# Graph update kernel, one core: half of the round-1 search units move to round 2, degree products go to row groups, n and z stay in PSUM, ScalarE issues the stores

## The chip, the core and the metric

The kernel runs on one core of a Trainium2 chip. The metric is the device time in microseconds (us) of one execution. Its engines are TensorE (PE in the rows, its weight loads PEld), VectorE (DVE), ScalarE (ACT), GpSimd (POOL) and SyncE (SP); each takes its own list of instructions in order, and semaphores order one engine's work against another's. ACTq, POOLq and SPq are the engines' instruction queues, from which DMAs are issued.

## What is computed

For 100000 nodes of 128 features and 25000 edges sorted by destination, two rounds of a gated update (GRU), and then a layer norm of x plus the result.

```python
deg = segment_sum(ones, dst); has_msg = (deg > 0)[:, None]
for t in range(2):
    m = concat([h[src], h[dst]], -1) @ W_msg[t].T + b_msg[t]
    agg = segment_sum(m, dst)
    gi = agg @ W_ih[t].T + b_ih[t];  gh = h @ W_hh[t].T + b_hh[t]
    r = sigmoid(ir + hr); z = sigmoid(iz + hz)
    n = tanh(inn + r * hn)
    h = where(has_msg, (1 - z) * n + z * h, h)
return layernorm(x + h)
```

## The kernel before

Only nodes that are the destination of an edge change. The edges are handled in 49 blocks (`NB`) of 512 edges (four tiles of 128), once in each round, so there are 98 steps: step g is block g in round 1 for g below 49, and block g - 49 in round 2 after that. In each step

- GpSimd gathers rows by indirect DMAs, one for each tile: in round 1 four of sources and four of destinations (L445), in round 2 four of sources from the table of updated rows (L445) and, eight blocks later, four scatters of finished rows to the output (L477). Buffers of gathered rows form rings of four.
- TensorE transposes the rows into psS and psD (L558, L567), then computes the gates (`gates`, L581 to L605): nine products of 128x512 in fp32, each recorded as two matmuls, and three small ones of six rows in bf16, `WB` times `degl` (L589, L592, L595), that add the degree times the bias of the message. psR collects r, psN the product for n, psI the input part of n, psZ z.
- VectorE runs the segment sums as a scan along the edges (`scan_src`, L977), multiplies by the degree (`times_deg`, L989), and does the element-wise steps: `reset_h` (L995), `add_input` (L1001), `h_minus_n` (L1008), `update` (L1015, L1019).
- ScalarE does the sigmoids (L745, L752) and the tanh (L757). In round 1 it also copies psD to hT (`evac_h`, L739) and the new rows from psH (`evac_rows`, L763).

Beside this chain a second job streams the whole of x through SBUF for the layer norm of rows that no edge touches: 98 pieces, two in nearly every step up to step 52. SyncE loads a piece (`ln_load`, L347) into one of eight buffers, VectorE takes its statistics (L881), and after each four pieces computes their coefficients in a chain of twelve small instructions (`ln_roots`, L1024 to L1038), ScalarE applies them in eight instructions of 128x128 (`ln_apply`, L771), and SyncE stores the piece (`ln_store`, L352). A load waits for the store of the piece that had the buffer before.

A third job, the search, finds where the updated row of each source lies. It goes in units of three tiles: ScalarE marks (`mark_above`, L785), TensorE multiplies (`find_rows`, twelve products of 129 columns, L633) into psV, ScalarE sums signs one step later (`sum_signs`, L793), and VectorE copies a column (`take_base`, L1074). After every fourth unit VectorE turns twelve tiles' results into row numbers (`place`, seven small instructions). 24 units lie in round 1, in steps 10 to 45, two steps of each three (`UNIT_STEP`); the other 42 lie one in each step of round 2 from step 49 on.

The order on each engine is written by hand. VectorE's step b begins with the update of step b - 1, the scan and the degree product of step b + 1 and the search; then statistics of the stream stand between `reset_h`, `add_input` and `h_minus_n`, and the coefficients at the end. ScalarE's step b in round 1 is: copy of psD for b + 1, four applies, sigmoid of r, search, six applies, tanh, four applies, sigmoid of z, rows of b - 1, the last two applies. SyncE's step b stores the rows of b - 2, loads the rows of ones and degrees for b + 2 (`same_load`, `deg_load`, `degl_load`), spills gathered rows, loads the search's row, and then alternates loads and stores of the stream.

Two waits matter for the change. TensorE may start psI for step g once `npre_done` says that `add_input` of g - 1 has read it, and psZ once `z_ready` says that the sigmoid of g - 1 has.

## Time and profile before

| | us |
|---|---|
| median of 3 runs | 1113.35 (1113.03 to 1113.45) |
| the profiled execution, whole | 1111.45 |
| its span, first to last instruction | 1109.7 |
| TensorE busy | 1037.3 (93%) |
| VectorE busy | 866.7 (78%) |
| ScalarE busy | 763.0 (69%) |
| GpSimd busy | 790.9 (71%) |

Times in rows count from the start of the span. A step is taken to begin at its first gate product (L581). Round 1's steps run from 21.4 to 557, round 2's from 581 to 1074. In a row of the timeline the columns are start, duration, engine, line, operation, output and inputs, shapes, and in brackets the idle time of the engine before it and what ended it. DMA-issuing instructions are not counted as busy on SyncE and ScalarE, but are on GpSimd's indirect ones.

### The profile page before, as it was taken

The page shows a single profiled execution, that of the slowest core. Times are in us where ns is not written, and L with a number is a line of the kernel's source. Part 1 is how long each engine was busy: PE and PEld are TensorE (multiplying, and loading weights), DVE is VectorE, ACT ScalarE, POOL GpSimd, SP SyncE. Part 2 cuts the span into 40 slices and gives each one's busy share as a digit, 9 for nine tenths or more (in the row PEclk, how much of TensorE's full clock was granted, in tenths as well). Part 3 has the DMA queues.
Part 4 walks back from the last instruction along what each step waited for, and adds up shares of the span by engine and source line. Part 5 has one row for each costly group of instructions (what it writes and reads, how often), then busy time and mean ns, then how long its engine had stood idle before and what let it go on. Part 6 is the DMA issues. An engine that isn't in the chain of part 4 may idle for free.

```text
span 1109.7 us, 15479 instructions
## 1 busy us (share of the span) xinstructions
PE 1037.3 (93%) x3895; PEld 503.4 (45%) x3895; DVE 866.7 (78%) x2172; ACT 763.0 (69%) x1904; POOL 790.9 (71%) x791
## 2 busy tenths in 40 slices
PE   4899999999999999999959899999999999999990
PEld 2444454445454454544424444444544454454440
DVE  4889988888878888788847887777877877878862
ACT  1396887999988999889957765555556555554331
POOL 6777777777777777775027377777777777777775
PEclk9899999999999999999979999999999999999995
DMA  6799899999999999999867544344334434333310
GB/s 208 240 313 362 286 311 340 314 375 347 318 341 320 362 348 337 323 331 349 294 225 226 168 125 114 115 128 120 116 119 122 116 118 126 117 112 100 104 53 30
DMA packets 125229, 246.04 MB, mean 222 GB/s; under 512 B 25742, under 2 KB 62521, under 8 KB 125140
## 3 DMA queue, kind: packets, MB, share of 16 engines
q1 hardware_dynamic: 96820, 193.47, 50.7%
q0 software_dynamic: 25088, 49.87, 15.3%
q10 hardware_dynamic: 3232, 1.72, 0.6%
q8 instruction: 32, 0.52, 0.2%
q14 instruction: 57, 0.47, 0.1%
HBM read 143.64 MB, written 102.88 MB: 222 GB/s over the span
## 4 chain that ended last, share of the span: by engine, by line
PE 50%; ACT 20%; DVE 18%; issue 7%; DMA 3%; POOL 1%; SPq 1%; ACTq 0%; DVEq 0%; POOLq 0%
ACT lnbuf L771 11%; PE psN L598 5%; DVE st L881 4%; PE psI L599 4%; PE psI L600 4%; PE psR L581 4%; PE psR L583 4%; PE psZ L603 4%; PE psR L585 4%; PE psZ L605 4%; PE psZ L604 4%; PE psV L633 2%; PE psS L558 2%; ACT psV L793 2%; PE psH L619 2%
## 5 line engine op out<-in xcount | busy, mean ns | idle before, releaser
L771 ACT ACTIVATE lnbuf<-lnbuf,small 128x128 f32<-128x128 f32 (+1 forms) x784 | 321.7, 488 | 13.8 <-DVE small L1038 13.7
L445 POOL DMA_INDIRECT srcbuf<-h_rows,pos x196 | 193.1, 985 | 113.2 <-DMA h_rows<-rows 53.7
L477 POOL DMA_INDIRECT out_rows<-h,idx x196 | 201.1, 1026 | 75.6 <-issue 52.5
L445 POOL DMA_INDIRECT dstbuf<-in_x,idx x192 | 194.8, 1015 | 58.5 <-issue 57.0
L445 POOL DMA_INDIRECT srcbuf<-in_x,idx x192 | 192.5, 1003 | 60.0 <-issue 57.0
L757 ACT ACTIVATE rn<-rn,bias 128x512 f32<-128x512 f32 x98 | 70.7, 722 | 127.6 <-DVE rn L1001 127.2
L881 DVE BATCH_NORM_STATS2 st<-lnbuf 128x6 f32<-128x256 f32 x392 | 148.1, 419 | 1.9 <-DMA lnbuf<-in_x 1.8
L745 ACT ACTIVATE rn<-psR,bias 128x512 f32<-128x512 f32 x98 | 66.7, 681 | 93.4 <-PE psR L589 78.1
L977 DVE TENSOR_TENSOR_SCAN aT<-same,aT,psS 128x512 f32<-128x512 bf16 x96 | 122.1, 1272 | 1.8 <-PE psS L558 1.8
L752 ACT ACTIVATE zz<-psZ,bias 128x512 f32<-128x512 f32 x98 | 66.5, 679 | 69.1 <-PE psZ L605 69.1
L1015 DVE TENSOR_TENSOR dd<-zz,dd 128x512 f32<-128x512 f32 x98 | 67.4, 688 | 55.0 <-ACT zz L752 54.9
L585 PE MATMUL psR<-dhT,WD 128*128 128x512 f32 x196 | 101.1, 598 | 4.4 <-DVE dhT L989 4.4
L599 PE MATMUL psI<-aT,WA 128*128 128x512 f32 x196 | 103.6, 611 | 0.0
L600 PE MATMUL psI<-dhT,WD 128*128 128x512 f32 x196 | 101.5, 599 | 0.0
L583 PE MATMUL psR<-aT,WA 128*128 128x512 f32 x196 | 100.8, 596 | 0.4 <-DVE aT L977 0.4
L605 PE MATMUL psZ<-dhT,WD 128*128 128x512 f32 x196 | 100.1, 592 | 0.0
L604 PE MATMUL psZ<-aT,WA 128*128 128x512 f32 x196 | 100.1, 592 | 0.0
L995 DVE SCALAR_TENSOR_TENSOR rn<-psN,bias,rn 128x512 f32<-128x512 f32 x98 | 72.9, 744 | 31.3 <-PE psN L598 30.3
L1001 DVE TENSOR_TENSOR rn<-rn,psI 128x512 f32<-128x512 f32 x98 | 66.5, 678 | 39.0 <-PE psI L600 38.2
L833 ACT ACTIVATE h<-h,f_small 128x128 f32<-128x128 f32 x196 | 80.1, 481 | 5.1 <-DVE f_small L1038 5.1
L785 ACT ACTIVATE above<-src_bc,edge_col 128x384 f16<-128x384 f32 (+1 forms) x132 | 73.3, 609 | 0.0
L558 PE MATMUL psS<-idw,srcbuf 128*128 128x128 f32 x392 | 59.6, 274 | 12.2 <-DMA srcbuf<-h_rows,pos 10.7
(189 smaller groups left out, 1827.2 us busy)
## 6 DMA issues: line engine op xcount, KB each, us to landing
lnbuf<-in_x SPq DMA_DIRECT2D x97, 512.0 KB, 7.4
out_rows<-lnbuf SPq DMA_DIRECT2D x97, 512.0 KB, 6.6
same<-rows_d SPq DMA_DIRECT2D x98, 128.0 KB
deg_rep<-deg_d SPq DMA_DIRECT2D x98, 128.0 KB
h_rows<-srcbuf SPq DMA_DIRECT2D x49, 256.0 KB
xd_spill<-dstbuf SPq DMA_DIRECT2D x49, 256.0 KB, 5.2
h_rows<-rows SPq DMA_DIRECT2D x49, 256.0 KB
dstbuf<-xd_spill SPq DMA_DIRECT2D x49, 256.0 KB, 2.7
```

The lines of the kernel that those rows point to most:

```text
L445: nc.gpsimd.indirect_dma_start(out=buf[:, tcol(t)], out_offset=None, in_=rows_of, in_offset=bass.IndirectOffsetOnAxis(ap=index(t), axis=0) ...
L477: nc.gpsimd.indirect_dma_start(out=out, out_offset=bass.IndirectOffsetOnAxis(ap=idx[:, 2, c:c + 1], axis=0), in_=h1[:, tcol(c)], in_offset ...
L558: last = nc.tensor.transpose(psS[:, tcol(t)], srcbuf[k][:, tcol(t)], ident)
L583: nc.tensor.matmul(psR[:, :], WA[t][:, r_], aT[v][:, :], start=False, stop=False)
L585: nc.tensor.matmul(psR[:, :], WD[t][:, r_], dhT[v][:, :], start=False, stop=False)
L599: nc.tensor.matmul(psI[:, :], WA[t][:, n_], aT[v][:, :], start=False, stop=False)
L600: nc.tensor.matmul(psI[:, :], WD[t][:, n_], dhT[v][:, :], start=False, stop=True).then_inc(i_done, 1)
L604: nc.tensor.matmul(psZ[:, :], WA[t][:, z_], aT[v][:, :], start=False, stop=False)
L605: nc.tensor.matmul(psZ[:, :], WD[t][:, z_], dhT[v][:, :], start=False, stop=True).then_inc(z_done, 1)
L771: last = nc.scalar.activation(lnbuf[s % LN_RING][0:n, r, :], lnbuf[s % LN_RING][0:n, r, :], ACT.Identity, bias=small[v][0:n, 4, c:c + 1], ...
L881: last = nc.vector.bn_stats(st[v][0:n, s % QUAD * (SUB // 2) + j, :], lnbuf[k][0:n, 2 * j:2 * j + 2, :].rearrange("p r f -> p f r"))
L977: nc.vector.tensor_tensor_scan(aT[v][:, :], same[v][:, :], psS[:, :], aT[1 - v][:, SLOTS - 1:SLOTS] if b >= 1 else 0.0, ALU.mult, ALU.add) ...
```

## The change

Five things change.

1. `UNITS_1` falls from 24 to 12: round 1 has twelve units of three tiles, one in each third step from step 12 to step 44. The other 160 tiles go as 40 units of four tiles, one in each step from 49 to 88. Three tiles of such a unit lie in psV, the fourth in psD. `place` still handles twelve tiles: after four small units, or after three of the larger.
2. The three degree products take their six rows from partitions 0, 32 and 64, with `degl` and `WB` held three times. They stand together behind the product for psN, which moves ahead of them. `degl_load` issues three DMAs of six rows instead of two of three.
3. tanh writes n to psI and the sigmoid of z writes to psZ, both in place of SBUF; `h_minus_n` and `update` read them there. So the waits ahead of psI and psZ become `updated` and `zd_done` of g - 1. The sigmoid of r waits for `tanh_done` instead of `updated`, the sigmoid of z no longer for `zd_done`.
4. `times_deg` in round 1 reads psD and not hT; the next transposes into psD wait for it.
5. The 98 stores of the stream are issued by ScalarE: a step's first piece behind its tanh, the rest near the start of the next step.

```diff
-UNITS_1 = 24
+UNITS_1 = 12
...
+GROUPS = 3
+BR = (GROUPS - 1) * 32 + 6
...
+    UNIT_TILES = [range(u * UNIT, (u + 1) * UNIT) for u in range(UNITS_1)]
+    UNIT_TILES += [range(t, t + TILES) for t in range(UNITS_1 * UNIT, NT, TILES)]
+    UNITS = len(UNIT_TILES)
+    UNIT_STEP = [12 + u * 35 // UNITS_1 for u in range(UNITS_1)] + [NB + u for u in range(UNITS - UNITS_1)]
...
+        def group(i):
+            return slice(32 * i, 32 * i + 6)
...
+        def unit_bank(i):
+            return (psV, i) if i < UNIT else (psD, i - UNIT)
...
-                for r in (1, 2):
-                    sp.dma_start(degl[d][3 * (r - 1):3 * r, :],
-                                 rows_d[r:r + 1, cols(b)].broadcast_to([3, SLOTS])).then_inc(degl_in[d], 16)
+                for i in range(GROUPS):
+                    sp.dma_start(degl[d][32 * i:32 * i + 6, :],
+                                 bass.AP(rows_d.tensor, EP + b * SLOTS, [[EP, 2], [0, 3], [1, SLOTS]]))\
+                      .then_inc(degl_in[d], 16)
...
+                pe.wait_ge(degl_in[d], (g // 3 + 1) * 16 * GROUPS)
+                if b == 0:
+                    pe.wait_ge(w_ready, t + 1)
+                nc.tensor.matmul(psR[:, :], WB[t][group(0), r_], degl[d][group(0), :], start=False, stop=True).then_inc(r_done, 1)
+                if g >= 1:
+                    pe.wait_ge(updated, g)
+                nc.tensor.matmul(psI[:, :], WB[t][group(1), n_], degl[d][group(1), :], start=True, stop=False)
+                if g >= 1:
+                    pe.wait_ge(zd_done, g)
+                nc.tensor.matmul(psZ[:, :], WB[t][group(2), z_], degl[d][group(2), :], start=True, stop=False)
...
-                    act.wait_ge(updated, g)
+                    act.wait_ge(tanh_done, g)
...
-                nc.scalar.activation(rn[:, :], rn[:, :], ACT.Tanh, bias=bias[g // NB][:, 2:3]).then_inc(tanh_done, 1)
+                nc.scalar.activation(psI[:, :], rn[:, :], ACT.Tanh, bias=bias[g // NB][:, 2:3]).then_inc(tanh_done, 1)
...
+            def ln_store(g, first):
+                pieces = [s for s in range(SUBS) if APPLY_STEP[s] == g]
+                for s in pieces[0:1] if first else pieces[1:]:
+                    k = s % LN_RING
+                    act.wait_ge(ln_done, s + 1)
+                    nc.scalar.dma_start(sub_rows(out, s), lnbuf[k][0:sub_p(s)]).then_inc(ln_out[k], 16)
```

TensorE, the gates of a step in round 1, before (with the semaphores that each row waits for):

```order
L581 MATMUL psR<-hT,WH 128x512 [waits hT_ready,r_ready]
L583 MATMUL psR<-aT,WA 128x512 [waits scan_a]
L585 MATMUL psR<-dhT,WD 128x512 [waits scanned]
L589 MATMUL psR<-degl,WB 128x512 [waits degl_in2]
L592 MATMUL psI<-degl,WB 128x512 [waits npre_done]
L595 MATMUL psZ<-degl,WB 128x512 [waits z_ready]
L598 MATMUL psN<-hT,WH 128x512 [waits rh_done]
L599 MATMUL psI<-aT,WA 128x512
```

The same place in the changed kernel:

```order
L585 MATMUL psR<-hT,WH 128x512 [waits hT_ready,r_ready]
L587 MATMUL psR<-aT,WA 128x512 [waits scan_a]
L589 MATMUL psR<-dhT,WD 128x512 [waits scanned]
L592 MATMUL psN<-hT,WH 128x512 [waits rh_done]
L596 MATMUL psR<-degl,WB 128x512 [waits degl_in2]
L599 MATMUL psI<-degl,WB 128x512 [waits updated]
L602 MATMUL psZ<-degl,WB 128x512 [waits zd_done]
L603 MATMUL psI<-aT,WA 128x512
```

The product for psN has moved ahead of the three degree products, and the second of these now waits for the whole update of the step before.

ScalarE, from the search of one step of round 1 to the first applies of the next, before:

```order
L793 ACTIVATE psV,signs<-psV,srcq 128x128 x2
L771 ACTIVATE lnbuf<-lnbuf,small 128x128 x4
L771 ACTIVATE lnbuf<-lnbuf,small 128x128 [waits ln_coef]
L771 ACTIVATE lnbuf<-lnbuf,small 128x128
L757 ACTIVATE rn<-rn,bias 128x512 [waits npre_done]
L771 ACTIVATE lnbuf<-lnbuf,small 128x128 x4
L752 ACTIVATE zz<-psZ,bias 128x512 [waits zd_done,z_done]
L763 ACTIVATE rows<-psH 128x512 [waits rows_out0,back_done]
L771 ACTIVATE lnbuf<-lnbuf,small 128x128 x2
L739 ACTIVATE hT<-psD 128x512 [waits diff_done,z_done,dst_turned]
L771 ACTIVATE lnbuf<-lnbuf,small 128x128 [waits ln_coef]
```

The same place in the changed kernel:

```order
L774 ACTIVATE lnbuf<-lnbuf,small 128x128
L760 ACTIVATE psI<-rn,bias 128x512 [waits npre_done]
L785 DMA out_rows<-lnbuf 128x1024 [waits ln_done]
L774 ACTIVATE lnbuf<-lnbuf,small 128x128 x4
L755 ACTIVATE psZ<-psZ,bias 128x512 [waits z_done]
L766 ACTIVATE rows<-psH 128x512 [waits rows_out0,back_done]
L774 ACTIVATE lnbuf<-lnbuf,small 128x128 x2
L744 ACTIVATE hT<-psD 128x512 [waits diff_done,z_done,dst_turned]
L785 DMA out_rows<-lnbuf 128x1024 [waits ln_done]
L774 ACTIVATE lnbuf<-lnbuf,small 128x128 [waits ln_coef]
```

One store stands behind the tanh, one behind the copy of psD.

## Rows read from the trace of the kernel before

**Rows 1.** Busy time by engine in two stretches (length first, then PE, PEld, DVE, ACT, POOL, clock, DMA)

```profile
121.97:556.74 434.77, 424.52 (x1606) 208.85 (x1605) 361.53 (x891) 392.32 (x988) 306.09 (x303) 0.99 0.95 333
638.59:1007.00 368.41, 368.41 (x1474) 178.55 (x1473) 285.69 (x700) 208.48 (x541) 282.13 (x284) 1.00 0.41 119
```

**Rows 2.** Timeline of TensorE in round 1: first gate product of three steps

```profile
371.18 1.02 PE L581 MATMUL psR<-hT,WH 128*128 128x512 f32 x2
...
381.86 1.02 PE L581 MATMUL psR<-hT,WH 128*128 128x512 f32 x2
...
391.84 1.02 PE L581 MATMUL psR<-hT,WH 128*128 128x512 f32 x2
```

**Rows 3.** Timeline of ScalarE in round 1: the sigmoid of z in successive steps

```profile
75.48 0.67 ACT L752 ACTIVATE zz<-psZ,bias 128x512 f32<-128x512 f32 x1
...
85.31 0.67 ACT L752 ACTIVATE zz<-psZ,bias 128x512 f32<-128x512 f32 x1
...
362.88 0.67 ACT L752 ACTIVATE zz<-psZ,bias 128x512 f32<-128x512 f32 x1
...
372.76 0.67 ACT L752 ACTIVATE zz<-psZ,bias 128x512 f32<-128x512 f32 x1
...
384.04 0.68 ACT L752 ACTIVATE zz<-psZ,bias 128x512 f32<-128x512 f32 x1
...
394.90 0.67 ACT L752 ACTIVATE zz<-psZ,bias 128x512 f32<-128x512 f32 x1
...
405.65 0.67 ACT L752 ACTIVATE zz<-psZ,bias 128x512 f32<-128x512 f32 x1
...
417.77 0.67 ACT L752 ACTIVATE zz<-psZ,bias 128x512 f32<-128x512 f32 x1
```

**Rows 4.** Timeline of VectorE in round 1: first half of one update

```profile
375.20 0.68 DVE L1015 TENSOR_TENSOR dd<-zz,dd 128x512 f32<-128x512 f32 x1
```

**Rows 5.** Timeline at the end of round 1: GpSimd's last gather, TensorE's last turn

```profile
519.20 0.95 POOL L445 DMA_INDIRECT dstbuf<-in_x,idx  x1 [0.31 <-issue]
...
543.57 0.60 PE L558 MATMUL psS<-idw,srcbuf 128*128 128x128 f32 x4
```

**Rows 6.** Timeline of GpSimd in round 2

```profile
634.57 1.02 POOL L477 DMA_INDIRECT out_rows<-h,idx  x1 [13.75 <-DMA out_rows<-lnbuf]
...
801.60 1.02 POOL L477 DMA_INDIRECT out_rows<-h,idx  x1 [0.30 <-issue]
...
811.87 1.02 POOL L477 DMA_INDIRECT out_rows<-h,idx  x1 [0.30 <-issue]
...
1082.45 1.50 POOL L477 DMA_INDIRECT out_rows<-h,idx  x1 [1.25 <-issue]
...
1087.99 0.98 POOL L477 DMA_INDIRECT out_rows<-h,idx  x1 [1.01 <-ACT h L833]
```

**Rows 7.** Timeline of TensorE in round 2: degree products and the next product

```profile
805.20 0.39 PE L589 MATMUL psR<-degl,WB 6*128 6x512 bf16 x1
...
805.65 0.37 PE L595 MATMUL psZ<-degl,WB 6*128 6x512 bf16 x1
...
805.95 1.12 PE L598 MATMUL psN<-h,WH 128*128 128x512 f32 x2
```

**Rows 8.** The stores' line, engine op and count: durations in ns min/median/max, first and last start

```profile
L352 SPq DMA_DIRECT2D out_rows<-lnbuf x98: 337/338/1498, 50.8 to 630.8; - x98
```

**Rows 9.** Timeline at the start: a DMA that ScalarE issues, and ScalarE's activation

```profile
10.72 0.39 ACTq L712 DMA_DIRECT2D h<-in_L_gnn_W_ih  x1
10.72 0.49 ACT L727 ACTIVATE WH<-psR 128x384 f32<-128x384 f32 x1
```

**Rows 10.** Costliest groups of the page: tanh and sigmoid of r

```profile
L757 ACT ACTIVATE rn<-rn,bias 128x512 f32<-128x512 f32 x98 | 70.7, 722 | 127.6 <-DVE rn L1001 127.2
L745 ACT ACTIVATE rn<-psR,bias 128x512 f32<-128x512 f32 x98 | 66.7, 681 | 93.4 <-PE psR L589 78.1
```

**Rows 11.** Who waited for whom (us in total, times, longest): TensorE's weight load ahead of psZ

```profile
PEld psZ L595 <- ACT zz L752: 21.3, 24, 1.8
```

More of the change, by code:

```diff
@@ L95, in build @@
         rn = sb("rn", [P, SLOTS])
-        zz = sb("zz", [P, SLOTS])
         dd = sb("dd", [P, SLOTS])
         same = [sb(f"same{k}", [P, SLOTS], BF16) for k in range(2)]
-        degl = [sb(f"degl{k}", [6, SLOTS], BF16) for k in range(3)]
+        degl = [sb(f"degl{k}", [GROUPS * 32, SLOTS], BF16) for k in range(3)]
         deg_rep = [sb(f"deg_rep{k}", [P, SLOTS], U16) for k in range(2)]
@@ L105, in build @@
         WH = [sb(f"WH{t}", [P, 3 * P]) for t in range(2)]
-        WB = [sb(f"WB{t}", [6, 3 * P], BF16) for t in range(2)]
+        WB = [sb(f"WB{t}", [BR, 3 * P], BF16) for t in range(2)]
         bias = [sb(f"bias{t}", [P, 4]) for t in range(2)]
@@ L117, in build @@
         signs = sb("signs", [P, NT])
-        find = [sb(f"find{k}", [P, BATCH * UNIT]) for k in range(4)]
-        above = [sb(f"above{c}", [P, UNIT * P], F16) for c in range(2)]
-        src_bc = [sb(f"src_bc{k}", [P, UNIT * P]) for k in range(2)]
+        find = [sb(f"find{k}", [P, BATCH_TILES]) for k in range(4)]
+        above = [sb(f"above{c}", [P, TILES * P], F16) for c in range(2)]
+        src_bc = [sb(f"src_bc{k}", [P, TILES * P]) for k in range(2)]
         hi_tab = [sb(f"hi_tab{c}", [P, P + 1], F16) for c in range(2)]
@@ L156, in build @@
         wihT = [over_h1(2 * 3 * P).rearrange("p (c g) -> p c g", c=2) for _ in range(2)]
-        bm_rep = [over_h1(2 * 6).rearrange("p (c r) -> p c r", c=2) for _ in range(2)]
+        bm_rep = [over_h1(2 * BR).rearrange("p (c r) -> p c r", c=2) for _ in range(2)]
         bias_f = over_h1(3 * P)
@@ L347, in ln_load @@
                 sp.dma_start(lnbuf[k][0:sub_p(s)], sub_rows(x, s)).then_inc(ln_in[k], 16)
-            def ln_store(s):
-                k = s % LN_RING
-                sp.wait_ge(ln_done, s + 1)
-                sp.dma_start(sub_rows(out, s), lnbuf[k][0:sub_p(s)]).then_inc(ln_out[k], 16)
             def spill(b):
@@ L365, in stream @@
             def stream(g):
-                loads = [s for s in range(SUBS) if STAT_STEP[s] == g + 1]
-                stores = [s for s in range(SUBS) if APPLY_STEP[s] == g]
-                for n in range(max(len(loads), len(stores))):
-                    for s in loads[n:n + 1]:
+                for s in range(SUBS):
+                    if STAT_STEP[s] == g + 1:
                         ln_load(s)
-                    for s in stores[n:n + 1]:
-                        ln_store(s)
             def list_store(done, d, t):
@@ L749, in sigmoid_z @@
                 act.wait_ge(z_done, g + 1)
-                if g >= 1:
-                    act.wait_ge(zd_done, g)
-                nc.scalar.activation(zz[:, :], psZ[:, :], ACT.Sigmoid, bias=bias[g // NB][:, 1:2])\
+                nc.scalar.activation(psZ[:, :], psZ[:, :], ACT.Sigmoid, bias=bias[g // NB][:, 1:2])\
                   .then_inc(z_ready, 1)
@@ L818, in _ @@
                 tanh(b)
+                ln_store(b, True)
                 ln_apply(b, 10, 14)
@@ L940, in _ @@
             dve.wait_ge(consts, 2)
-            link(nc.vector.tensor_tensor(sel[0:6, 0:3], ident[0:6, 0:3], ident[0:6, 3:6], ALU.add))
+            for i in range(GROUPS):
+                one = ident[group(i), 32 * i:32 * i + 6]
+                last = nc.vector.tensor_tensor(sel[group(i), 0:3], one[:, 0:3], one[:, 3:6], ALU.add)
+            link(last)
             def gate_bias(t):
@@ L950, in bias_rows @@
                 if t == 1:
-                    take(bias_f[0:6, :], psV[0:6, 0:3 * P], n)
+                    take(bias_f[0:BR, :], psV[0:BR, 0:3 * P], n)
                 dve.wait_ge(w_taken, n)
```

81 lines of the change are left out of this document (41 added, 40 removed).

## The prediction

> **What bounds the kernel now.** I read the share of busy time first: TensorE 93%, which looks like the bound everywhere. It isn't, so I cut the trace at step starts [rows 1]. The second stretch holds 36 steps of round 2, from step 54 on: 368.41 us, 10.25 each, with TensorE busy throughout. The first holds 40 steps of round 1, 8 to 47: 434.77 us, 10.87 each, with ScalarE busy 90%, VectorE 83%, and the DMA engines 95%.
>
> What TensorE alone would need in round 1 is seen where it waits for nothing: 10.68 us for a step with a search unit and 9.98 for one without [rows 2], so 0.70 for a unit, 0.23 for a tile. 40 steps with 24 units come to 416; 19 us are lost to waits. The waits view names one: TensorE stood 24 times ahead of psZ for the sigmoid of z [rows 11]. So round 1 is paced by a loop between ScalarE and VectorE, and I read its period from sigmoid of z to sigmoid of z [rows 3]: 9.88 us in a step that only marks, 11.28 in one that marks and sums, 10.86 in one that only sums, 10.75 in one that marks but follows a step with coefficients (their chain delays the update: it starts 2.44 us after the sigmoid of z instead of about 0.7 [rows 3, 4]), and 12.12 in one that marks, sums and holds `place`. An early step without search took 9.83.
>
> Then the engine that nobody waits for, GpSimd. In round 2 eight transfers take 10.27 us (scatter to scatter [rows 6]), with 0.30 us between them, which is the issue alone. So GpSimd is as full as TensorE, from its restart at 634.57, where it had waited 13.75 us for the last stores of the stream, until the end: near the end it waits only 1.25 and 1.01 us, that is 1.7 us beyond the issue [rows 6]. Whatever makes TensorE faster in round 2 can't bring the end nearer than that, measured from the restart. In round 1 GpSimd ends its gathers at 520.15 and TensorE turns the last block at 543.57 [rows 5]: 23 us of room.
>
> **Part 1, the search.** Per three steps before: a mark-only step (9.88 or 10.75, mean 10.3), one with both (11.28), one with sums (10.86), and `place` in every second triple at 12.12 - 11.28 = 0.84, so 0.42: 32.9 us, or 10.95 a step, near the 10.87 measured. After: mark (10.3), sum (10.9), and one with neither. The last is 9.83 by the row; behind coefficients it is VectorE that is late, so I take the 10.75 of the marking step; mean 10.3. With 0.2 for `place`: 31.7. That saves 1.2 for each of 13 triples, 15.6 us, and leaves about 10.5 us a step. TensorE's own need there is 9.98 + 0.23 = 10.2 even if part 2 saves nothing, so it doesn't become the bound.
>
> Round 2 gets 36 tiles more, 36 x 0.23 = 8.3 us of TensorE, to be set against part 2. ScalarE and VectorE were busy 57% and 78% of that stretch [rows 1] and hide theirs.
>
> **Part 2, row groups.** The first and the last of the three degree products start at 805.20 and 805.65, and the next product at 805.95 [rows 7]. If they run at the same time, the two later ones vanish: 0.45 us a step at most, zero at least; I take 0.35 to 0.4, because none of the three depends on another. In round 2 that is 48 x 0.4 = 19 us against 8.3: TensorE needs 10.08 for a step instead of 10.25. But GpSimd needs 10.27. In round 1 it only makes TensorE wait longer. So this part brings nothing by itself; it pays for the moved tiles. The product for psN ahead of the three delays the sigmoid of r by one product (its two recorded matmuls last 1.02 us together [rows 2]); in round 1 that sigmoid comes late on ScalarE anyway.
>
> **Part 3, n and z in PSUM.** tanh from SBUF takes 722 ns, the sigmoid from PSUM 681 [rows 10]; the side written isn't shown. Bounds 0 and 0.04 us for each of two activations, as much for each of three VectorE operations; on the loop about 0.08 x 39 = 3 us. The Trainium skill ("ScalarE: Activation LUTs", What happens when an exp ACTIVATE runs) says that ScalarE writes PSUM with less latency than SBUF; the rows fit that for reading only, and the sum stays as it is.
>
> The price is in the waits. psI of step g now needs the whole update of g - 1, two VectorE operations of 0.68 [rows 4] behind the sigmoid. TensorE reaches that point about four products into a step (some 3.5 us, an estimate from [rows 2]), half a microsecond later than it reached psZ. So the sigmoid of z must come up to one microsecond earlier, and TensorE will stand there in nearly every step of round 1. Queued behind it are the products for n and z, then the turns. From the wait to the next step's start it has some 6 us of work, and back to the same wait 9.6 (10.3 with a unit). As the other loop takes 10.5, this one fits inside. Step 51 ends with three coefficient chains on VectorE, and there the wait stands ahead of more work than the one in `back` did; I put 2 us on TensorE for it, off the end's path.
>
> **Part 4, stores by ScalarE.** 72 in steps 9 to 47 at 0.34 us (at most 1.50) [rows 8]. A DMA that ScalarE issues runs beside its activation: both start at 10.72 [rows 9]. One store stands behind a tanh of 0.72 [rows 10], the other behind a copy of 512 columns of nearly that length, so the cover is there; if it were not, 72 x 0.34 = 24 us. I take 0.05 each, 3 us. SyncE no longer stands for finished pieces, but a store comes later than before by up to a tanh. At the end the last store stands behind the search of step 53 on ScalarE, so GpSimd's restart moves by 0 (if ScalarE's queue issues ahead of its activations) to about 3 us (the sums of three tiles cost 11.28 - 9.88 = 1.4 [rows 3], a fourth tile and the marks as much again); with the shorter steps before it, +1.
>
> **Sum.** Against the profiled execution's 1111.45: -15.6 (search) -3 (PSUM) +3 (stores) +1 (waits that don't quite fit) +1 (restart; round 2 otherwise as long as before) = -13.6, so 1098. The median lies 1.9 above: **1100 us**.
>
> **The rivals.**
> - *GpSimd's room is used up.* If the loop shrinks more than I think (each step at TensorE's 9.6 to 10.3), round 1 can save 21 us before TensorE waits for gathered rows [rows 5]: 1091.
> - *TensorE is the bound after all.* By its 93% the row groups save 98 x 0.45 = 44 us: 1069. Against it stand GpSimd's transfers [rows 6].
>
>   The Trainium skill ("TensorE: Matmul & The Clock Gate", Part 3: Packing small matmuls) has matmuls in distinct row groups run concurrently, some 4 ns apart. By that rule nearly the whole 0.45 is saved on TensorE, and if TensorE were the bound the time would be this rival's. No row of the kernel before shows two row groups.
> - *Round 1 hardly shrinks.* The DMA engines are 95% busy there [rows 1], the same bytes in less time make landings later, and a load waits for a store that now comes later; or waits at `updated` leave TensorE idle long enough that its clock falls. Half the gain gone: 1107.
> - *Nothing:* such losses take it all, or half of it and the row groups don't overlap: then TensorE needs 10.48 a step in round 2, 0.21 more than GpSimd, 8 us in 40 steps. 1113.
> - *Slower: ScalarE pays for its stores.* If an issue isn't hidden, because the wait for `ln_done` holds the instructions behind it, ScalarE's loop grows by 24 us where it is the pace. It decides from 0.24 us exposed for each store; at 0.34 the sum is about +8: 1121.
>
> **How the numbers follow.** Forecast 0.48 (1094 to 1105), GpSimd's room 0.08, TensorE everywhere 0.06, half the gain 0.16, nothing 0.06, slower 0.16. A measurement here tells about 0.2%, 2.2 us, from no change. Faster: 0.48 + 0.08 + 0.06 + 0.16 = 0.78; same 0.06; slower 0.16. The range from 1088 to 1114 leaves out the 44 us case and most of the slower one.
>
> **What would show it.** Right: 40 steps of round 1 at about 10.5 us, TensorE idle ahead of psI for `updated` in most of them; the three degree products within 0.1 us of each other; round 2 with GpSimd back to back at 10.27 and waiting for nothing at the end, while TensorE ends its last step some us earlier relative to that; stores beside a tanh. Wrong: applies that start later than the activation ahead of them ends (stores), VectorE waiting for `lnbuf` (DMA), or a round 2 shorter than before by over 3 us.

## The result, and the profile after

The changed kernel takes **1096.45 us** (median of 4 runs, 1096.02 to 1097.75) against 1113.19 (4 runs): a ratio of 0.985, 95% interval 0.9835 to 0.9869. The profiled execution took 1097.75, its span 1095.8; before it was 1111.45, so the profiles differ by 13.7. The medians differ by 16.7.

The page's busy times: TensorE has lost 26 us of work (1037.3 before), GpSimd 31 (790.9).

```profile
PE 1011.5 (92%) x3895; PEld 501.0 (46%) x3895; DVE 866.2 (79%) x2201; ACT 760.0 (69%) x1876; POOL 759.5 (69%) x791
```

The windows of the same steps as [rows 1], 8 to 47 and the 36 from step 54 on; then four short ones that are needed further down, three around step 22 and one in step 52. Columns as in [rows 1].

```profile
123.03:546.57 423.54, 406.29 (x1462) 200.30 (x1461) 353.24 (x853) 368.21 (x885) 281.36 (x299) 0.98 0.95 335
634.27:995.26 360.99, 360.99 (x1607) 182.75 (x1606) 289.12 (x753) 224.71 (x610) 276.31 (x279) 1.00 0.45 127
...
260.00:272.00 12.00, 12.00 (x40) 5.43 (x38) 9.59 (x30) 9.90 (x28) 9.03 (x10) 1.00 1.02 383
274.67:279.36 4.69, 4.69 (x8) 1.92 (x9) 4.69 (x10) 3.22 (x9) 3.67 (x4) 0.64 1.00 333
279.36:290.00 10.64, 10.64 (x37) 5.27 (x36) 8.39 (x17) 9.79 (x23) 8.00 (x9) 1.00 0.99 350
615.00:620.00 5.00, 5.00 (x11) 2.39 (x12) 4.19 (x13) 2.57 (x7) 0.00 (x0) 0.50 0.18 52
```

Round 1's 40 steps shrank from 434.77 to 423.54 us, 10.59 a step; the 36 of round 2 take 360.99, 10.03 a step. Then GpSimd, which answers to [rows 6]: its last gather ahead of the idle time, its restart, its last scatter.

```profile
610.36 0.94 POOL L448 DMA_INDIRECT srcbuf<-h_rows,pos  x1 [0.30 <-issue]
628.46 1.02 POOL L480 DMA_INDIRECT out_rows<-h,idx  x1 [17.16 <-DMA out_rows<-lnbuf]
...
1088.28 0.98 POOL L480 DMA_INDIRECT out_rows<-h,idx  x1 [0.30 <-issue]
```

The restart comes 6.1 us earlier than before (634.57), and the last scatter, 459.82 us on, 13.9 earlier (1102.15, 467.58 us after its restart). So less than half of the gain was made ahead of the restart. The other 7.8 us were won in round 2, where GpSimd was to be the floor.

Five marks make the table for all kernels below, in us of the profiled execution: the length of steps 8 to 47; the restart, where GpSimd's long idle time in step 52 or 53 ends; from there to the start of the last scatter (356 transfers); from the first gate product of step 97 to that last scatter ("tail"); and the mean of GpSimd's transfers in that stretch, from the durations that its rows print. The tail tells who is last. Where GpSimd waits for finished rows near the end, it is 28.0 to 28.2 (27.6 or 27.7 with scatters nine blocks behind); where it is longer, GpSimd is behind with transfers of its own. The marks are of one execution of each kernel, which can lie some us from the median: 3.9 below it in the kernel without row groups, 3.6 above it in the one with the stores on SyncE. The ratios go by runs of the kernel before that were made beside each kernel.

| kernel | median | ratio to before | steps 8-47 | restart | to last scatter | tail | mean transfer |
|---|---|---|---|---|---|---|---|
| before | 1113.19 | 1 | 434.8 | 634.6 | 467.6 | 28.04 | 1.004 |
| changed | 1096.45 | 0.985 | 423.5 | 628.5 | 459.8 | 29.59 | 0.990 |

### The profile page after: what moved, and what is told of

It reads as the page before. It is cut to its first block, busy times and chain, and to the rows that moved or that the text cites. A ratio compares the mean times of both kernels' runs of the same rounds, so it can differ in the third digit from the quotient of the medians.

```text
span 1095.8 us, 15439 instructions
## 1 busy us (share of the span) xinstructions
PE 1011.5 (92%) x3895; PEld 501.0 (46%) x3895; DVE 866.2 (79%) x2201; ACT 760.0 (69%) x1876; POOL 759.5 (69%) x791
## 4 chain that ended last, share of the span: by engine, by line
PE 61%; DVE 19%; ACT 11%; issue 5%; DMA 2%; POOL 1%; ACTq 0%; SPq 0%; DVEq 0%; POOLq 0%
PE psI L603 7%; PE psI L604 6%; PE psZ L607 5%; PE psR L585 5%; PE psR L587 5%; PE psR L589 5%; PE psZ L608 5%; PE psN L592 5%; PE psZ L609 5%; ACT lnbuf L774 5%; DVE st L897 4%; PE psV L638 3%; PE psS L561 3%; PE psH L623 3%; PE psR L596 2%
## 5 line engine op out<-in xcount | busy, mean ns | idle before, releaser
L448 POOL DMA_INDIRECT srcbuf<-h_rows,pos x196 | 190.4, 972 | 123.2 <-DMA h_rows<-rows 61.6
L480 POOL DMA_INDIRECT out_rows<-h,idx x196 | 196.7, 1003 | 76.5 <-issue 55.4
L448 POOL DMA_INDIRECT srcbuf<-in_x,idx x192 | 181.3, 944 | 66.5 <-issue 57.2
L448 POOL DMA_INDIRECT dstbuf<-in_x,idx x192 | 181.7, 946 | 58.5 <-issue 57.0
L760 ACT ACTIVATE psI<-rn,bias 128x512 f32<-128x512 f32 x98 | 67.7, 690 | 72.2 <-DVE rn L1022 70.8
L603 PE MATMUL psI<-aT,WA 128*128 128x512 f32 x196 | 115.9, 674 | 0.0
L755 ACT ACTIVATE psZ<-psZ,bias 128x512 f32<-128x512 f32 x98 | 63.4, 647 | 72.2 <-PE psZ L609 72.2
L1036 DVE TENSOR_TENSOR dd<-psZ,dd 128x512 f32<-128x512 f32 x98 | 67.3, 687 | 53.3 <-ACT psZ L755 53.3
L604 PE MATMUL psI<-dhT,WD 128*128 128x512 f32 x196 | 107.2, 630 | 0.0
L561 PE MATMUL psS<-idw,srcbuf 128*128 128x128 f32 x392 | 59.7, 275 | 12.5 <-DMA srcbuf<-h_rows,pos 11.1
L795 ACT ACTIVATE above<-src_bc,edge_col 128x512 f16<-128x512 f32 (+1 forms) x104 | 66.6, 696 | 0.0
```

What stands on the lines that cost most here:

```text
L448: nc.gpsimd.indirect_dma_start(out=buf[:, tcol(t)], out_offset=None, in_=rows_of, in_offset=bass.IndirectOffsetOnAxis(ap=index(t), axis=0) ...
L480: nc.gpsimd.indirect_dma_start(out=out, out_offset=bass.IndirectOffsetOnAxis(ap=idx[:, 2, c:c + 1], axis=0), in_=h1[:, tcol(c)], in_offset ...
L561: last = nc.tensor.transpose(psS[:, tcol(t)], srcbuf[k][:, tcol(t)], ident)
L603: nc.tensor.matmul(psI[:, :], WA[t][:, n_], aT[v][:, :], start=False, stop=False)
L604: nc.tensor.matmul(psI[:, :], WD[t][:, n_], dhT[v][:, :], start=False, stop=True).then_inc(i_done, 1)
```

## Experiments on the changed kernel: one part undone at a time

**Row groups undone.**

```diff
-nc.tensor.matmul(psI[:, :], WB[t][group(1), n_], degl[d][group(1), :], ...
+nc.tensor.matmul(psI[:, :], WB[t][group(0), n_], degl[d][group(0), :], ...
-nc.tensor.matmul(psZ[:, :], WB[t][group(2), z_], degl[d][group(2), :], ...
+nc.tensor.matmul(psZ[:, :], WB[t][group(0), z_], degl[d][group(0), :], ...
```

> The changed kernel, but with all three degree products of a step in the first row group (partitions 0 to 5), so that they go through TensorE one after the other again; order, waits, copies of the degree rows and all else as changed. The prediction's theory: the groups bring nothing by themselves, since round 1 goes at the pace of the ScalarE-VectorE loop and round 2 at GpSimd's: within 1.5 us of the changed kernel, 1095 to 1098. Rival, from the trace of the changed kernel: its steps without a search unit repeat at 9.56 us, a pace without jitter that looks like TensorE's own, and round 2 goes at 10.05 on TensorE: then each step that TensorE sets pays the 0.43 us that the groups save there, some 25 in round 1 and most of 48 in round 2: 11 to 25 us, 1107 to 1121.

Measured: 1117.57 us (5 runs), ratio 1.0040 (1.0022 to 1.0058). The groups are worth 21 us in this kernel, and without them it is slower than before the change. The steps of round 2 take 10.48 us instead of 10.05, and GpSimd waits for ScalarE's finished rows. Its timeline (waits in brackets), behind it TensorE's last step and the last scatter, 28.10 apart:

```profile
1073.93 0.98 POOL L480 DMA_INDIRECT out_rows<-h,idx  x1 [4.71 <-ACT h L846]
1083.04 0.98 POOL L480 DMA_INDIRECT out_rows<-h,idx  x1 [4.27 <-ACT h L846]
...
1076.07 1.02 PE L585 MATMUL psR<-h,WH 128*128 128x512 f32 x2
...
1104.17 0.98 POOL L480 DMA_INDIRECT out_rows<-h,idx  x1 [0.30 <-issue]
```

So TensorE sets round 2 there. The rival is right, with the loss of the profiled execution in round 2: restart to last scatter takes 477.1, while steps 8 to 47 are no longer than in the changed kernel (421.1). No pair of products took over 1.3 us in those steps, against 12 in the changed kernel. That execution took 1113.63, though; where the other 4 us of the median lie isn't shown.

**The search undone** (all units three tiles, 24 in round 1).

```diff
-UNITS_1 = 12
+UNITS_1 = 24
-UNIT_TILES += [range(t, t + TILES) for t in range(UNITS_1 * UNIT, NT, TILES)]
+UNIT_TILES += [range(t, min(NT, t + UNIT)) for t in range(UNITS_1 * UNIT, NT, UNIT)]
-UNIT_STEP = [12 + u * 35 // UNITS_1 ...
+UNIT_STEP = [10 + u * 37 // UNITS_1 ...
```

> The changed kernel with the search as it was before: 24 units of three tiles in round 1 and three-tile units in round 2 too; all else as changed. The prediction's theory (12 units fewer in round 1 at 0.7 us each, and 0.23 us more per step of round 2 that costs nothing): 8 to 15 us slower than the changed kernel, 1104 to 1112. Rival, that the gain came with PSUM, stores or groups: within 3 us of it, 1094 to 1099.

Measured: 1118.19 us (5 runs), ratio 1.0046 (1.0030 to 1.0062), 22 us slower than the changed kernel; above the range of the theory. Steps 8 to 47 take 439.7 (16.2 more), and the restart comes 15.8 later.

**The stores back on SyncE.**

On ScalarE four such calls go; on SyncE, in `stream(g)`, a store stands behind each load.

```diff
-                ln_store(b, True)
...
+                    for s in stores[n:n + 1]:
+                        ln_store(s)
```

> The changed kernel with the stores of the normalised pieces issued by SyncE again, each behind the load of the next piece. The prediction's theory (a store costs 0.05 us where ScalarE issues it, beside a tanh): 2 us faster to 1 us slower than the changed kernel, 1094 to 1098. Rival: GpSimd's round 2 became 7.8 us shorter than before because SyncE's queue lost its stores: then 5 to 9 us slower, 1101 to 1106, with GpSimd at 10.2 us a step again behind its restart.

Measured: 1104.23 us (4 runs), ratio 0.9916 (0.9898 to 0.9934), 7 us slower. The loss is the rival's, its place isn't. GpSimd's stretch stays at 459.7; it is round 1 that grows, by 10.0 us in steps 8 to 47. VectorE waits for the pieces it has to take statistics of. The group of L895 from this kernel's page (busy, mean ns, idle before):

```profile
L895 DVE BATCH_NORM_STATS2 st<-lnbuf 128x6 f32<-128x256 f32 x392 | 149.4, 420 | 9.4 <-DMA lnbuf<-in_x 8.9
```

and the same group of the changed kernel:

```profile
L897 DVE BATCH_NORM_STATS2 st<-lnbuf 128x6 f32<-128x256 f32 x392 | 148.0, 421 | 0.0
```

In SyncE's queue a load stands behind a store that waits for its scaling, so it starts late: the store of 311.11 us comes 2.9 us behind the end of the issue ahead of it (a load), and the next step's loads stand behind it. VectorE's waits for loads are 7.4 us in steps 8 to 47; the way from there to the 10.0 is argued, not shown.

**n and z back in SBUF, both rounds.**

```diff
-pe.wait_ge(updated, g)      (ahead of psI)
+pe.wait_ge(npre_done, g)
-pe.wait_ge(zd_done, g)      (ahead of psZ)
+pe.wait_ge(z_ready, g)
-nc.scalar.activation(psZ[:, :], psZ[:, :], ACT.Sigmoid, ...)
+nc.scalar.activation(zz[:, :], psZ[:, :], ACT.Sigmoid, ...)
-nc.scalar.activation(psI[:, :], rn[:, :], ACT.Tanh, ...)
+nc.scalar.activation(rn[:, :], rn[:, :], ACT.Tanh, ...)
```

> The changed kernel with n and z in SBUF again and the waits that go with it (the psI product behind n's sum, the psZ product behind z's sigmoid, sigmoid r behind the update of the step before). The prediction's theory (PSUM is worth 3 us): 2 to 5 us slower, 1098 to 1102. Rival: the stalls ahead of the psI product on the update and the stretches at the half clock behind them (steps 7, 22, 46 and 52) belong to the PSUM part and cost as much as it saves: 1 us slower to 6 us faster, 1090 to 1097, with no stall on the update. Second rival, that ScalarE and VectorE writing less to SBUF is what made GpSimd's transfers shorter: its 467 us from restart to last transfer come back, 6 to 9 us slower in round 2 alone.

Measured: 1103.58 us (4 runs), ratio 0.9916 (0.9898 to 0.9933), 7 us slower, above the range of the theory, and both rivals at once, each with a larger effect than it named: steps 8 to 47 are 7.1 us *shorter* (416.4) and the restart comes 9.9 earlier, but GpSimd then needs 475.8 instead of 459.8, with a mean transfer of 1.034. The tail of 35.90 says that GpSimd is last.

| kernel | median | ratio | steps 8-47 | restart | to last scatter | tail | mean transfer |
|---|---|---|---|---|---|---|---|
| without row groups | 1117.57 | 1.0040 | 421.1 | 627.1 | 477.1 | 28.10 | 1.002 |
| search as before | 1118.19 | 1.0046 | 439.7 | 644.3 | 463.2 | 34.50 | 0.999 |
| stores on SyncE | 1104.23 | 0.9916 | 433.6 | 638.7 | 459.7 | 29.58 | 0.989 |
| n, z in SBUF | 1103.58 | 0.9916 | 416.4 | 618.6 | 475.8 | 35.90 | 1.034 |

## Experiments on the kernel before: one part added at a time

**The search alone** (the hunks of the diff on units, `unit_bank`, `take_base`, `place`).

```diff
-UNITS_1 = 24
+UNITS_1 = 12
+UNIT_TILES += [range(t, t + TILES) for t in range(UNITS_1 * UNIT, NT, TILES)]
```

> The kernel before with the search part alone: 12 units of three tiles in round 1, units of four tiles over psV and psD in round 2; degree products, n and z in SBUF and SyncE's stores as before. The prediction's term for the search (12 units off round 1 at 0.7 us, and what goes with them): 10 to 16 us faster than before, 1098 to 1103. New theory, from the runs so far: TensorE sets round 2 too, its steps there become 10.48 us without the row groups (10.25 before), 41 times: 9.5 us are given back there, so the part alone brings 0 to 8 us: 1106 to 1114, with the last scatter again 28.0 us behind the last step's first gate product.

Measured: 1106.54 us (4 runs), ratio 0.9934 (0.9917 to 0.9950). The second theory holds. Round 1 gains more than predicted, 19.6 us in 40 steps, and round 2, at 10.48 a step, gives 7.3 back.

**The stores alone** (the hunks on `ln_store` and `stream`).

```diff
-                    for s in stores[n:n + 1]:
-                        ln_store(s)
+                ln_store(b, True)
```

> The kernel before with the stores alone moved from SyncE to ScalarE, beside the tanh. The prediction's term: 3 us slower, 1112 to 1117. New theory, from the changed kernel with SyncE's stores (8 us slower, its normalised pieces' loads late): loads no longer queue behind stores that wait for the scaling; before, VectorE waits 1.9 us in all for such a piece, so that here it is worth 0 to 3 us: 1110 to 1114.

Measured: 1115.62 us (10 runs), ratio 1.0017 (1.0007 to 1.0028): 2 us slower, as the prediction's term had it.

**The row groups alone**, with the order and the three copies of the degree rows that they need. The product of degree and h reads psD in round 1 here too; that part of the change was never tried by itself.

```diff
+nc.tensor.matmul(psN[:, :], WH[t][:, 2 * P:3 * P], h, ...)     (now ahead of the three)
-nc.tensor.matmul(psI[:, :], WB[t][:, n_], degl[d][:, :], ...
+nc.tensor.matmul(psI[:, :], WB[t][group(1), n_], degl[d][group(1), :], ...
```

> The kernel before with the row groups alone, and the order that goes with them (psN ahead of the three degree products, three copies of the degree rows, the product of degree and h read from psD); search, n and z, and stores as before. The prediction's theory: the groups bring nothing by themselves, 1112 to 1115, with GpSimd as the bound of round 2: about 466 to 468 us from its restart to its last transfer, and more than 28.04 us between the last step's first gate product and that transfer. Rival: TensorE sets round 2 and most of round 1: 0.43 us in some 60 steps, 1085 to 1095. Second rival: transfers of GpSimd get longer when the other engines do more in the same time, as in the run with n and z in SBUF (476 us): 3 to 9 us slower in round 2, and round 1 decides, 1110 to 1122.

Measured: 1128.95 us (4 runs), ratio 1.0132 (1.0108 to 1.0156): 15 us *slower*, beyond all three ranges; the mechanism is the second rival's, at a higher price than it named. TensorE's steps fall to 9.82 us until GpSimd holds them up (mostly 10.2 to 11.5 from step 74 on). GpSimd needs 479.0 with a mean transfer of 1.044, the longest of all, 11.4 us more than before. The other 6.4 are lost ahead of the restart, where VectorE waits 6.6 us for pieces of the stream in steps 8 to 47 (1.4 before); why these loads come late wasn't tried. Two rows of VectorE and three of GpSimd from this kernel's timeline show where a transfer gets long:

```profile
785.21 0.68 DVE L1037 TENSOR_TENSOR dd<-zz,dd 128x512 f32<-128x512 f32 x1
785.93 0.69 DVE L1041 TENSOR_TENSOR hT<-rn,dd 128x512 f32<-128x512 f32 x1
...
784.02 0.94 POOL L458 DMA_INDIRECT srcbuf<-h_rows,pos  x1 [0.30 <-issue]
785.27 1.51 POOL L490 DMA_INDIRECT out_rows<-h,idx  x1 [0.30 <-issue]
787.09 1.00 POOL L490 DMA_INDIRECT out_rows<-h,idx  x1 [0.30 <-issue]
```

The scatter of 785.27 lies beside two operations whose operands are all in SBUF, and takes 1.51 instead of 1.02. In the changed kernel, where z is in psZ, a scatter that starts about as far into the same operation has nothing of it; a product of degree and h, all in SBUF still, does it there:

```profile
804.70 0.69 DVE L1036 TENSOR_TENSOR dd<-psZ,dd 128x512 f32<-128x512 f32 x1 [0.67 <-ACT psZ L755]
804.75 1.02 POOL L480 DMA_INDIRECT out_rows<-h,idx  x1 [0.30 <-issue]
...
767.01 0.67 DVE L1010 TENSOR_TENSOR dhT<-deg_rep,h 128x512 f32<-128x512 uint16 x1
767.11 1.42 POOL L480 DMA_INDIRECT out_rows<-h,idx  x1 [0.30 <-issue]
```

**n and z in PSUM alone** (the diff of the SBUF run, turned round, on the kernel before).

```diff
-pe.wait_ge(npre_done, g)
+pe.wait_ge(updated, g)
```

> The kernel before with n and z in PSUM in both rounds, and the waits that go with it, and nothing else. The prediction's theory (PSUM is worth 3 us): 1109 to 1112. Theory from the runs so far: GpSimd's transfers are long (1.2 to 1.5 us instead of 0.94 to 1.0) only beside an operation of VectorE whose operands all lie in SBUF; with n and z in PSUM its transfers take 0.96 to 0.99 us on average in round 2 (1.004 before), but TensorE sets round 2 there (28.04 us from the last step's first gate product to the last scatter), so nothing comes of it, and in round 1 TensorE stands for the update at a product that comes earlier in the step: 2 to 12 us slower, 1115 to 1125.

Measured: 1129.75 us (4 runs), ratio 1.0158 (1.0137 to 1.0179): 16 us slower by the medians, 18 by the ratio, beyond both theories. The restart is 12.9 later, 6.1 of it already lost by step 8, and although the mean transfer is the shortest of all, nothing comes of it behind the restart: with TensorE at 10.25 a step GpSimd waits for finished rows.

| kernel | median | ratio | steps 8-47 | restart | to last scatter | tail | mean transfer |
|---|---|---|---|---|---|---|---|
| search alone | 1106.54 | 0.9934 | 415.2 | 619.6 | 474.9 | 28.04 | 1.014 |
| stores alone | 1115.62 | 1.0017 | 434.2 | 637.4 | 467.5 | 28.04 | 1.001 |
| groups alone | 1128.95 | 1.0132 | 438.0 | 641.0 | 479.0 | 35.90 | 1.044 |
| PSUM alone | 1129.75 | 1.0158 | 437.8 | 647.4 | 470.9 | 28.23 | 0.982 |

The four parts alone add up to 27 us slower (by the ratios); together they are 17 us faster. Undone one by one, they are worth 21, 22, 7 and 7.

## Experiments past the change

**n and z in SBUF in round 1, in PSUM in round 2.**

```diff
-pe.wait_ge(updated, g)
+pe.wait_ge(npre_done if g <= NB else updated, g)
-pe.wait_ge(zd_done, g)
+pe.wait_ge(z_ready if g <= NB else zd_done, g)
```

> The changed kernel with n and z in SBUF in round 1 (waits as before the change) and in PSUM in round 2. Theory, from the run with SBUF in both rounds: the wait for the update ahead of the psI product costs round 1 about 10 us, and PSUM shortens GpSimd's transfers in round 2 by 13 to 16 us, so each round has its better half here: GpSimd's restart near 618.6, its last transfer 460 us on: 7 to 10 us faster than the changed kernel, 1086 to 1090. Rival: the shorter transfers of GpSimd come from something else than n and z: then as the run with SBUF in both, 1102 to 1105. Second rival: a later wait eats the earlier start: 1092 to 1097.

Measured: 1089.18 us (4 runs), ratio 0.9785 (0.9755 to 0.9814), 7 us faster than the changed kernel, as the theory had it: restart 620.0, then 459.8.

**And scatters nine blocks behind.**

```diff
-OUT_LAG = 8
+OUT_LAG = 9
```

> The one before, with the scatters of the output rows nine blocks behind the gathers instead of eight, so that one gather more runs in the idle time ahead of GpSimd's restart. Theory: GpSimd is the bound of the end by some 2.5 us over TensorE (28.0 us from the last step's first gate product to the last scatter where TensorE ends last), and a gather of four transfers takes 5.2 us off it: 2 to 4 us faster than with eight, 1083 to 1087. Rival: the gather cannot start before its ring buffer is free and delays the restart as much: within 1 us of it.

Measured: 1087.33 us (4 runs), ratio 0.9764 (0.9736 to 0.9791). 1.9 us faster in the medians, just short of the theory, and the two intervals don't separate it from nothing. The tail falls from 29.58 to 27.59, and GpSimd waits for finished rows again near the end, so it is no longer last.

**z in PSUM in round 1 too, n in SBUF.**

```diff
-pe.wait_ge(z_ready if g <= NB else zd_done, g)
+pe.wait_ge(zd_done, g)
-nc.scalar.activation(zz[:, :] if g < NB else psZ[:, :], psZ[:, :], ...
+nc.scalar.activation(psZ[:, :], psZ[:, :], ...
```

> The kernel with scatters nine blocks behind and n in SBUF in round 1, but z in PSUM in round 1 too, so that the psZ product waits for the z times difference product and the psI product waits only for n's sum. Theory: it is the wait for the update ahead of psI, 0.69 us later than the z product, that costs round 1 its 10 us: here no such loss, round 1 within 2 us of the one with both in SBUF or up to 3 us shorter (0.03 us less for each of two operations a step, and no wait of the sigmoid for the z product): 1084 to 1089. Rival: any wait of TensorE for VectorE's tail of the step, z's too, costs the round as much: 1093 to 1097.

Measured: 1090.53 us (4 runs), ratio 0.9807 (0.9776 to 0.9839), between the two theories: steps 8 to 47 take 417.5 against 414.9. So most of round 1's loss hangs on the wait for the update. That the 2.6 us are the price of the wait for z is likely, but with runs from 1089.43 to 1095.13 the time doesn't show it.

**One chain of coefficients moved behind the update of step 51.**

```diff
-if b >= 2 and b % 2 == 0:
+if b >= 4 and b % 2 == 0:
     y_root((b - 2) // 2, range(ROOT_STEPS))
...
+if b == 3:
+    y_root(0, range(ROOT_STEPS))
```

The new call stands behind `times_deg` and ahead of the search. Scatters stay nine blocks behind.

> The kernel with scatters nine blocks behind, and one chain of coefficients on VectorE, the first of the final rows, moved from the end of step 51 behind the update, scan and degree product of step 52, where three such chains stand in a row ahead of the update for which the psI product waits. Theory: TensorE stands 5.35 us there and then runs four products at the half clock, about 4 us more; without the third chain it stands 2.5 us less, and if the clock then holds, 4 more: step 52 takes 11.5 to 15.5 us instead of 18.1, the restart of GpSimd, which waits for stores from the same step, comes 0 to 4 us earlier: 1 to 5 us faster, 1082 to 1086. Rival: the restart hangs on the stream's last piece and not on TensorE: then GpSimd stays the bound of the end and the time within 1 us, 1086 to 1088.

Measured: **1085.63 us** (4 runs), ratio 0.9753 (0.9726 to 0.9780), the lowest median of all, 11 us faster than the changed kernel by the ratios. The theory's range holds the time at its upper edge, but the step from nine blocks alone is 1.7 us in the medians, and the two intervals don't separate it from nothing. In the traces step 52, at 14.89 us, is down from 18.14, and the step behind it is up from 10.05 to 11.38, so 1.9 us are won over both. Three timelines of TensorE in step 52 show why it was long. Before, it stood 2.84 us and went on at full speed (granted clock 1.00 from 623.30 to 628.00):

```profile
623.33 0.66 PE L619 MATMUL psH<-idw,hT 128*128 128x128 f32 x4 [2.84 <-DVE hT L1019]
623.83 1.02 PE L603 MATMUL psZ<-h,WH 128*128 128x512 f32 x2
```

In the changed kernel it stands 5.35 us and goes on at the half clock (the window from 615.00 above has 0.50, the level of 1.2 GHz):

```profile
614.96 0.60 PE L599 MATMUL psI<-degl,WB 6*128 6x512 bf16 x1 [5.35 <-DVE hT L1040]
614.97 0.60 PE L602 MATMUL psZ<-degl,WB 6*128 6x512 bf16 x1
615.50 2.08 PE L603 MATMUL psI<-aT,WA 128*128 128x512 f32 x2
617.37 1.91 PE L604 MATMUL psI<-dhT,WD 128*128 128x512 f32 x2
```

With the chain moved it stands 2.81 us, 2.54 less than before that move. The clock still falls, for about 4 us. From the first row to the next step it takes 8.17 us, against 8.88 with nine blocks alone, so of the step's 3.25 us the shorter wait gave 2.54 and the clock 0.71, not the 4 us that the theory hoped for:

```profile
603.32 0.48 PE L600 MATMUL psI<-degl,WB 6*128 6x512 bf16 x1 [2.81 <-DVE hT L1044]
603.74 2.08 PE L604 MATMUL psI<-aT,WA 128*128 128x512 f32 x2
605.60 1.67 PE L605 MATMUL psI<-dhT,WD 128*128 128x512 f32 x2
607.55 1.02 PE L608 MATMUL psZ<-h,WH 128*128 128x512 f32 x2
```

| kernel | median | ratio | steps 8-47 | restart | to last scatter | tail | mean transfer |
|---|---|---|---|---|---|---|---|
| SBUF in round 1 | 1089.18 | 0.9785 | 414.4 | 620.0 | 459.8 | 29.58 | 0.990 |
| and nine blocks | 1087.33 | 0.9764 | 414.9 | 616.5 | 461.2 | 27.59 | 0.992 |
| and z in PSUM | 1090.53 | 0.9807 | 417.5 | 618.4 | 461.3 | 27.69 | 0.992 |
| nine blocks, chain moved | 1085.63 | 0.9753 | 414.7 | 612.4 | 462.5 | 27.60 | 0.988 |

In the last three the idle time ends with the gather of block 9, as soon as TensorE frees its buffer; their first scatter starts 5 to 6 us behind it (621.5 in the second, 618.3 in the fourth).

## Why the prediction was right, and where it was not

The time came out 3.5 us under the forecast, well inside the range, and the profiles' difference (13.7) is the sum's 13.6. That is largely luck. The medians differ by 16.7, so the agreement to 0.1 us is that of two single executions. And the sum put all of it ahead of the restart and none behind; it was 6.1 ahead and 7.8 behind.

*The pace of round 1* was put at 10.5 us and came to 10.59, but by other terms. The search was put at 15.6 us for its 13 triples; alone it brings 19.6 in 40 steps. The direction holds, the size was too small. Two readings behind it were off. The prediction put 19 us of round 1 to waits of TensorE, but [rows 1] leave it idle for 10.3; seven pairs of products took over 1.3 us instead of 1.02 there, 5.3 us too much in all. And 12.12 - 11.28 is not `place` alone: the 11.28 us step has the late update of [rows 4] in it, while in the other the update starts 0.70 us behind the sigmoid of 405.65.

*PSUM, put at -3,* is the term that failed in round 1: it costs 9.1 us in steps 8 to 47 (423.54 against 414.39 with SBUF there). The operations did get shorter, within the bound of 0.04 us: tanh takes 690 ns instead of 722.

```profile
L760 ACT ACTIVATE psI<-rn,bias 128x512 f32<-128x512 f32 x98 | 67.7, 690 | 72.2 <-DVE rn L1022 70.8
```

But "this one fits inside" was wrong for the steps with coefficients. The waits view of the changed kernel (us in total, times, longest) has, where [rows 11] had the sigmoid of z:

```profile
PE psI L599 <- DVE h L1040: 21.6, 17, 3.7
PE psI L599 <- DVE hT L1040: 6.0, 2, 5.3
```

Seventeen waits in round 1, 14 of them in steps 8 to 47, not "nearly every step", and long ones. Step 22 shows one whole: the update's end behind a chain of coefficients on VectorE (first row), then TensorE.

```profile
273.10 0.19 DVE L1059 SCALAR_TENSOR_TENSOR small<-st,small 128x32 f32<-128x32 f32 x1
273.20 0.68 DVE L1036 TENSOR_TENSOR dd<-psZ,dd 128x512 f32<-128x512 f32 x1
273.92 0.69 DVE L1040 TENSOR_TENSOR h<-psI,dd 128x512 f32<-128x512 f32 x1
...
274.67 0.39 PE L599 MATMUL psI<-degl,WB 6*128 6x512 bf16 x1 [2.61 <-DVE h L1040]
276.01 1.91 PE L604 MATMUL psI<-dhT,WD 128*128 128x512 f32 x2
277.72 1.80 PE L607 MATMUL psZ<-hT,WH 128*128 128x512 f32 x2
279.36 1.02 PE L608 MATMUL psZ<-aT,WA 128*128 128x512 f32 x2
```

Behind 2.61 us of idle time the clock is at 0.64 on average for 4.69 us (the windows above), and 1.00 before and after. The prediction named this fall as a rival's cause and gave it no price of its own. In steps 8 to 47 the pairs of products that took over 1.3 us instead of 1.02 are 12 with 10.3 us too much in the changed kernel, and 5 with 3.6 in the one with SBUF there. The waits for the update and for the sigmoid of z in these steps are 17.2 against 13.6. The two differences, 6.7 and 3.6, come to 10.3 for the 9.1 measured. Their split is not firm: the same steps took 414.9 and 414.7 us in two kernels that are alike in them, once with 8 slow pairs (5.4 us) and 12.5 us of idle time, once with none and 16.7.

*The stores, put at +3,* cost 2 alone, as said. In the changed kernel they save 7. The cover is there: an issue of 0.34 us starts with the tanh.

```profile
245.71 0.69 ACT L760 ACTIVATE psI<-rn,bias 128x512 f32<-128x512 f32 x1
245.72 0.34 ACTq L785 DMA_DIRECT2D out_rows<-lnbuf  x1
```

What was missed is what leaves SyncE's queue: the prediction wrote that SyncE no longer stands for finished pieces, and gave that no value. In the changed kernel VectorE never waits for a load of the stream.

*The row groups* start as the forecast had it and as the Trainium skill has it ("TensorE: Matmul & The Clock Gate", Part 3: Packing small matmuls): all three at once, and the next product 0.32 us on; [rows 7] had 0.75.

```profile
262.12 0.38 PE L596 MATMUL psR<-degl,WB 6*128 6x512 bf16 x1
262.12 0.39 PE L599 MATMUL psI<-degl,WB 6*128 6x512 bf16 x1
262.12 0.38 PE L602 MATMUL psZ<-degl,WB 6*128 6x512 bf16 x1
262.44 1.12 PE L603 MATMUL psI<-aT,WA 128*128 128x512 f32 x2
```

They save 0.43 us a step, and TensorE's step in round 2 is 10.05 against a forecast of 10.08. "Brings nothing by itself" was too kind: alone they cost 15.

*GpSimd as a floor*: this is the step that failed worst. The prediction took its 10.27 us for eight transfers as fixed, found 1.7 us of waits, and concluded that round 2 could end 1.7 us sooner at most. It ended 7.8 sooner, past the 3 us that the prediction had named as a sign of being wrong. GpSimd is last in the changed kernel, as forecast (it never waits beyond the issue, and the tail is 29.59); but its price is not fixed. Its busy time from restart to last transfer fell from 357.9 to 352.7 us, by 5.3, as these windows show (before, changed; the last transfer's own time included). Its waits fell by the other 2.5: beside the two of [rows 6] there was one of 1.06 us, which the prediction left out (last row, from before).

```profile
634.57:1103.14 468.57, 449.93 (x1735) 216.00 (x1733) 355.07 (x878) 246.52 (x623) 357.93 (x356) 0.98 0.38 110
628.46:1089.27 460.81, 440.13 (x1866) 219.51 (x1864) 358.58 (x924) 262.10 (x685) 352.67 (x356) 0.98 0.41 117
...
1080.22 0.98 POOL L477 DMA_INDIRECT out_rows<-h,idx  x1 [1.06 <-ACT h L833]
```

The 10.27 was a row of eight transfers without a long one; on average eight took 10.54 us before and 10.36 after. Before, TensorE and GpSimd were nearly level, and GpSimd's pace depends on what VectorE does beside it.

*The restart*: put at +1, it came 3.8 later relative to step 49 (53.55 us behind it before, 57.32 after). Step 52 grew by 5.2 us, not 2, and not off the path: the stream's last stores come from its ScalarE. Moving the chain takes 3.3 of it back in that step (18.14 to 14.89, 1.3 of them lost again in the next), and the restart comes 4.1 earlier.

One thing stays open: the start. Steps 0 to 7 end between 120.8 and 128.1 us in these profiles, latest in the kernel with PSUM alone, and each is one execution; how much of that is the kernel's wasn't tried.

## What to carry to other kernels

Where two engines were level, a part that helped one of them was worth little or less than nothing until the others came with it; look for the interval that stays constant when one of them is last (here 28.0 us) and read from it who is. A duration read from a trace is not a property of the instruction: ask what else the engines did beside it, and what the change does to that. A wait that moves to an earlier product can cost twice, by its length and by the half clock behind it. Work that nobody waits for belongs behind the operation that somebody does wait for: in step 52 that cut the wait by half, though the time it saved, 1.7 us, is no more than the noise.

## What the runs showed of the hardware

**Indirect transfers of GpSimd are long only beside an operation of VectorE with two inputs in SBUF.** I counted GpSimd's transfers of over 1.15 us in steps 8 to 47 and 56 to 95, and the operations of VectorE with 512 columns, two inputs and no operand in PSUM.

| kernel | round 1: long, of | round 2: long, of |
|---|---|---|
| before | 45 of 302 | 12 of 311 |
| groups alone | 28 of 300 | 51 of 302 |
| n, z in SBUF | 26 of 302 | 38 of 304 |
| PSUM alone | 8 of 295 | 3 of 314 |
| changed | 0 of 298 | 8 of 306 |

Every one of the long transfers overlaps such an operation, in all fourteen kernels. In the changed kernel's round 1 there is none of these operations (the degree product reads psD), and none of 298 transfers is long. Overlap alone isn't enough: of 165 transfers that overlap such an operation in round 2 of the groups-alone kernel 51 were long, in the kernel before 12 of 170.

What decides is where in the operation the transfer starts. The fourteen kernels have 8494 transfers in those steps, 554 of them long, and all 554 start 0 to 0.38 us behind the start of such an operation, which itself lasts 0.67 to 0.69. Of the 474 that start 0.04 to 0.36 us behind one, 465 are long. Of the 1191 that start as far behind an operation of 512 columns and two inputs with an operand in PSUM, and not also behind one of the first kind, none is. The earlier in the operation, the more is added: the mean is 1.46 us for a start 0.05 to 0.08 us behind, 1.21 for 0.30 to 0.32, and from 0.52 on none takes over 1.03. So a shift in phase between the two engines changes the price, which is how a faster TensorE could make GpSimd slower. These are counts over kernels that differ in more; no run moved the phase alone.

The Trainium skill ("SBUF — State Buffer", Who interferes with whom) says that an instruction of VectorE with two SBUF inputs contends with one of GpSimd that reads SBUF, since its second input comes through a shared read interface, and that with at most one SBUF input it doesn't. The counts agree with both halves. The same section infers that such an operation leaves the generation of descriptors alone; for indirect transfers the measurement decides, and they take up to 1.54 us instead of 0.94 to 1.02.

**The clock.** After 2.61 us of idle time in step 22 and 5.35 in step 52 of the changed kernel the granted clock fell to 1.2 GHz for some microseconds; after 2.84 us in step 52 of the kernel before it stayed at 1.00, and after 2.81 us in the same step with the chain moved it fell again (0.64 on average from 603.32 to 608.00). Idle time alone doesn't tell which it will be.
